# Making the rest of the messages straight from the product's PSUM bank

**Profile.** How to read it: one execution, slowest core, us unless ns; L and a number is a source line. 1 busy time by engine, 2 the same in 40 slices (tenths; PEclk the granted TensorE clock), 3 DMA queues, 4 the chain that set the end, 5 groups by cost and what they waited for, 6 DMA issues and landing times.

```text
span 132.2 us, 4059 instructions; the slowest of 8 cores (129.4 to 132.2 us)
## 1 busy us (share of the span) xinstructions
PE 109.9 (83%) x1593; PEld 102.9 (78%) x1593; DVE 95.6 (72%) x317; ACT 49.1 (37%) x116; POOL 70.6 (53%) x90
## 2 busy tenths in 40 slices
PE   6698889919989989968999978999699999986300
PEld 7586589918979989957999968999699999976200
DVE  1458999992999999994267997697448678659600
ACT  3024453513544425404344444325164454422000
POOL 0029725950546785945435856736763673682530
PEclk9999999995999999996799997569999999999555
DMA  4899150121201230121320213121302131210110
GB/s 70 187 226 268 55 170 0 33 54 33 54 0 30 57 74 15 35 52 32 79 58 5 54 41 73 30 57 31 91 5 50 38 79 41 52 40 5 45 42 5
DMA packets 20157, 7.82 MB, mean 59 GB/s; under 512 B 16546, under 2 KB 19494, under 8 KB 20134
## 3 DMA queue, kind: packets, MB, share of 16 engines
q1 hardware_dynamic: 19878, 6.99, 22.6%
q0 software_dynamic: 256, 0.52, 1.1%
HBM read 5.57 MB, written 1.90 MB: 56 GB/s over the span
## 4 chain that ended last, share of the span: by engine, by line
DVE 39%; PE 32%; issue 8%; POOL 6%; DMA 4%; SPq 2%; ACT 2%; another core or an unknown queue 2%; POOLq 1%; DVEq 0%
DVE take L915 15%; PE Z L571 11%; DVE mrest L944 6%; PE PS L549 4%; DMA adj_in<-in_adj_dram 4%; POOL out_dram L827 4%; PE Z L576 3%; PE PS L535 3%; POOL mlo L798 2%; DVE perm L885 2%; DVE uvrest L936 2%; DVE Wparts L927 2%; DVE sT L955 2%; PE PU L517 2%; DVE degdiag L870 2%
## 5 line engine op out<-in xcount | busy, mean ns | idle before, releaser
L571 PE MATMUL Z<-parts,take 128*128 128x128 bf16 x528 | 51.8, 225 | 1.0 <-DVE take L915 0.8
L798 POOL TENSOR_TENSOR mlo<-mrest 128x512 bf16<-128x512 f32 x31 | 32.6, 1052 | 35.3 <-DVE mrest L944 35.2
L571 PEld LDWEIGHTS Z<-parts,take 128*128 128x128 bf16 x528 | 40.9, 106 | 1.9 <-issue 1.5
L688 ACT ACTIVATE m<-Z 128x512 f32<-128x512 f32 (+1 forms) x48 | 26.8, 560 | 31.8 <-PE Z L576 29.7
L576 PE MATMUL Z<-ustack,CB 99*128 99x128 bf16 x154 | 35.2, 228 | 0.0
L944 DVE TENSOR_TENSOR mrest<-m 128x512 f32<-128x512 f32 x32 | 23.8, 745 | 5.3 <-ACT m L688 5.2
L915 DVE TENSOR_TENSOR take<-rank,CB 128x112 bf16<-128x112 bf16 (+9 forms) x88 | 24.7, 345 | 0.0
L535 PE MATMUL PS<-W,m 128*128 128x32 f32 (+1 forms) x96 | 17.5, 265 | 0.4 <-DVE W L929 0.4
L535 PEld LDWEIGHTS PS<-W,m 128*128 128x128 f32 x96 | 15.8, 203 | 1.3 <-DVE W L929 0.9
L549 PE MATMUL PS<-Wparts,mlo 128*128 128x96 bf16 (+3 forms) x128 | 16.4, 193 | 0.0
L549 PE MATMUL PS<-Wparts,mrest 128*128 128x96 bf16 (+3 forms) x128 | 16.0, 193 | 0.0
(11 more groups left out here) (96 smaller groups left out, 183.3 us busy)
## 6 DMA issues: line engine op xcount, KB each, us to landing
bounce<-parts SPq DMA_DIRECT2D x14, 96.0 KB, 2.1
ustack<-bounce SPq DMA_DIRECT2D x14, 96.0 KB, 2.1
CB<-in_tables_bf_dram SPq DMA_DIRECT2D x3, 352.0 KB, 6.4
ustack<-bounce SPq DMA_DIRECT2D x14, 72.0 KB, 2.4
CF<-in_tables_f_dram SPq DMA_DIRECT2D x1, 289.0 KB, 6.1
adj_in<-in_adj_dram SPq DMA_DIRECT2D x2, 128.0 KB, 3.7
x_in<-in_x_dram SPq DMA_DIRECT2D x2, 128.0 KB, 5.0
w_in<-in_L_gnn_w_dram SPq DMA_DIRECT2D x1, 256.0 KB, 5.1
```

What stands on the lines that cost most here:

```text
L571: mm(o, take[:, g, 128 * t:128 * t + 128], parts[:, s, p, D:2 * D], start=(p == 0), stop=False)
L688: nc.scalar.activation(m[:, k % 2, tiles, :], Z[q][:, 0:tiles.stop - tiles.start, :], ACT.Relu).then_inc(m_ok[q], 1)
L798: P.tensor_tensor(mlo[:, k % 2, tiles, :], rest, top(rest), ALU.subtract).then_inc(mlo_ok[q], 1)
```

**Timings so far.**

| what | us |
|---|---|
| timed runs, median of 3 | 134.09 (132.94 to 134.38) |
| profiled execution, span of the slowest core (all cores 129.4 to 132.2) | 132.2 |
| PE busy | 109.9 (83%) |
| DVE busy | 95.6 (72%) |
| POOL busy | 70.6 (53%) |
| ACT busy | 49.1 (37%) |

**Task.**

```python
for l in range(2):
    ai = jnp.einsum('bnd,od->bno', h, w1[l][:, :d])
    aj = jnp.einsum('bnd,od->bno', h, w1[l][:, d:])
    m = jax.nn.relu(ai[:, :, None, :] + aj[:, None, :, :] + b1[l])
    m = jnp.einsum('bijd,od->bijo', m, w2[l]) + b2[l]
    msg = (m * adj_mask[..., None]).sum(axis=2)
    h = h + msg
out = layernorm(x + h)
```

**Change tried.** DVE's `mrest` of a quad is made by one `scalar_tensor_tensor`, max(Z, 0) minus the top of `m`, and no longer by a subtraction of two views of `m`. The f32 operand comes from PSUM in place of SBUF; the other operand, and the wait for ACT's `m_ok`, stay. PE's next product into `Z[q]` now waits for `mrest_ok[q]` as well as for `m_ok[q]`.

```diff
                 if k:
                     pe.wait_ge(m_ok[q], k)
+                    if q < SPLIT_QUADS:
+                        pe.wait_ge(mrest_ok[q], k)
                 tiles = range(4 * q, min(4 * q + 4, TILES))
...
                 dve.wait_ge(m_ok[q], k + 1)
                 tiles = slice(4 * q, 4 * q + 4)
                 a = m[:, k % 2, tiles, :]
-                V.tensor_tensor(mrest[:, k % 2, tiles, :], a, top(a), ALU.subtract).then_inc(mrest_ok[q], 1)
+                V.scalar_tensor_tensor(out=mrest[:, k % 2, tiles, :], in0=Z[q][:, 0:4, :], scalar=0.0, in1=top(a),
+                                       op0=ALU.max, op1=ALU.subtract).then_inc(mrest_ok[q], 1)
```

**Forecast.** No single engine was taken to bound throughout: DVE paces about 20 to 60 us, PE mostly after. Of a 2.0 us tail, 0.7 to 0.9 counts, less PE's part 0.6: 134.1 - 0.6 = 133.5 us, 80% range 132.0 to 134.9.

**Outcome.** Change in run time: -2.7%.

The changed kernel takes 129.81 us (median of 4 runs, 128.91 to 130.63), the kernel before beside it 134.24 us. The ratio is 0.973, with a 95% interval of 0.967 to 0.979: 2.7% faster, about 3.6 us. In a second set of runs it was 129.80 us and 0.972 (0.968 to 0.977). In some runs the cores of one die show a lower clock and the time is some per cent longer; ratios, spans and comparable runs in this text leave such runs out, so 0.973 is not the quotient of the two medians (0.967). The slowest core's span in the profiled execution fell from 132.2 to 128.8 us; that execution took 130.63 us as a whole.

A forecast was written before the change was run, and what follows sets the result against it.

The forecast's parts named there:

- The duration of the new instruction: DVE's mrest reading PSUM: 512 columns at 1.05 ns each should take about 683 ns, so the median hardly moves.
- two other lines that read PSUM: Wparts, 661 to 678 ns for 498 columns, and a scalar_tensor_tensor, 414 ns for 256; they gave 1.05 ns a column.
- the tail: Stretched part of DVE's 32 subtractions, taken for DVE and POOL meeting at SBUF: 62 ns each, 2.0 us, should go.
- Only the stretch that DVE paces counts: From about 20 to 60 us, 12 to 15 subtractions: 0.7 to 0.9 us saved, counted as 0.6 after PE's work.
- The added wait costs nothing: PE's wait for mrest before the next product into the bank: one mrest ended 1.4 us ahead, so no cost.
- the forecast's way to end slower: Where DVE runs late, the held bank stops PE 0.1 us in each of 30 waits: 137.1 us.

**Why the prediction was wrong.**

**The main cause.** In the kernel before, DVE's subtraction had both inputs in SBUF, and when it started while POOL ran a `tensor_tensor` that reads SBUF, with more than about 0.1 us of it left, DVE stood still until POOL had finished. This made the subtraction take up to 2.26 us in place of 0.68, and cost 3.6 us per core in the mean. Read from PSUM, the same 32 instructions never take over 0.69 us. With the new form of the instruction and the new wait of PE kept, but the operand read from SBUF again, the stretches came back (up to 2.22 us) and the one comparable run took 132.4 us, within the kernel before's range (132.32 to 134.01). The changed kernel is 2.7% faster.

The Trainium skill, "SBUF — State Buffer", section "Who interferes with whom", says that a VectorE instruction with two SBUF inputs contends with a GpSimd instruction that reads SBUF, and not with one that only writes it. The rows here agree on both halves: 28 of 28 subtractions that began with over 0.05 us of POOL's `mlo` to run were stretched, 0 of 28 with one operand in PSUM, and 0 of 8 when POOL wrote zeros there without reading.

**The duration of the new instruction: right.** It was forecast at 683 ns from two other lines that read PSUM, and measured 683 in the mean, with the median nearly as before (692 and 679 on one core). The two lines were of two kinds of instruction, so a match to the nanosecond is partly luck. That the tail would go, and that it came from DVE and POOL meeting at SBUF, was right as well.

**The size of the tail: too small.** The prediction took 745 - 683 = 62 ns each, 2.0 us in all, from the page, and the page shows one core. The other seven cores lost 2.4 to 4.9 us in these instructions. At the spot where four cores have a subtraction of 2.2 us, the page's core has none; it shows DVE idle for 2.1 us ahead of another instruction there, which no run explains. Read on all cores, the tail was 3.6 us in the mean, where the forecast's sum had 2.0.

**"Only the stretch that DVE paces counts": wrong, and the step that failed most.** The prediction kept 0.7 to 0.9 us of the 2.0, since PE bounds the kernel after 60 us, and took some more off, down to 0.6. With the PSUM operand in the last eight turns alone, all behind 60 us, the kernel ran 2.2% faster than before; with the first eight alone, 2.0%. On cores with a mean clock of 0.945 or more the two halves bring 1.67 and 1.45 us, and the whole 2.8. PE's share of busy time after 60 us was high, but PE still waited for `sT`, the sums that DVE takes out of PSUM for PE's next product and which stand in DVE's order behind delayed work. In the mean of the eight cores these waits sum to 3.9 us before and 2.0 after; one of them was 1.43 us before and 0.78 after. So 0.6 us was forecast where the kernel gained 3.6.

**The granted clock: left out.** With the stretched work ahead of it, PE's wait near 79 us for DVE's `sT` was 1.43 us; without, it was 0.78. Behind the longer wait 4 of 8 cores had a granted clock of 0.5, that is 1.2 GHz, from about 81 to 88 us; behind 0.78 us none had it. Putting 0.7 us of work on DVE ahead of that `sT` in the changed kernel brought the wait to 1.47 us, and 6 of 8 cores fell to the half clock behind it; the same work placed just behind the `sT` left the wait at 0.78 us, let no core fall, and cost nothing that the ratio shows (0.973). The Trainium skill, "TensorE: Matmul & The Clock Gate", section "Part 1: The HAM clock gate (the "warmup" mystery)", says that a monitor sets this clock by how busy PE has recently been; the falls behind the longer pause agree. Of the 3.2 us that the mean core gained (129.67 to 126.47), 2.8 are there between cores with a mean clock of 0.945 or more, which leaves about 0.4 for the clock. That is an estimate: such cores of the kernel before differ by 0.7 us between two sets of runs (128.72 and 129.39).

**The added wait costs nothing: right.** On none of the eight cores does PE wait for the subtraction after the change, and the forecast's way to end slower, 0.1 us in each of 30 waits, did not happen.

**What stays open.** Six extra instructions, 3.6 us of DVE time without POOL, put at five of the places of the old stretches, brought back only 1.6 us on the mean core. So a microsecond of DVE's time has no fixed price in this kernel: its place decides. POOL lost time too: its `base`, `adjw` and `hsum` together took 15.9 us per core before and 14.6 after (the longest `base` fell from 1172 to 747 ns), and what this was worth by itself was not measured. DVE also gained outside the subtraction: its `key` and `perm`, with one input tensor each and stretched beside POOL, fell from 6.3 to 5.5 us per core as their places in time moved. And near 67 us PE paused up to 1.45 us for nothing that the profile shows, on 5 of 8 cores with the change and on 3 of 8 (up to 0.95 us) before; in a second execution of the changed kernel it was 3 of 8, up to 1.54 us. Whether the change has a part in that is open.

**What to carry to other kernels.**

When a VectorE instruction has a median near its minimum and a maximum far above it, look at what GpSimd does at its start, and on every core, since the page's core can be the mildest. If both of its inputs lie in SBUF and one of them still stands in PSUM, reading it there freed both engines here, for the price of holding the bank; see how long ahead of the bank's next write the read ends. Don't take one SBUF input for safe in every form, though: `perm`, with one input tensor, took up to 1.07 us beside POOL in place of 0.27. And don't discount a delay because another engine is busier there: follow the waits that the busier engine still has, and look at its granted clock behind the longest.

**What the runs showed of the hardware that was not expected.**

A wait of PE of 1.43 to 1.48 us was followed by the half clock on 4 of 8 cores (the kernel before) and on 6 of 8 (0.7 us of work put ahead of the `sT`), and waits of 0.78, 0.99 and 1.15 us at that place by none of 8 each. The cores that fell and those that didn't had the same wait (1.43 us on core 3, and 1.44 on core 4, which kept the full clock), so its length alone doesn't decide. Nor does what PE waits for: in the changed kernel core 3 fell as well, from 68.6 to 72.0 us, behind a pause of 1.29 us that ended for no reason the profile shows, while core 5 kept the full clock behind one of 1.45 us. Of core 3:

```profile
67.01 0.33 PE L573 MATMUL Z<-parts,take 128*128 128x128 bf16 x3 [1.29 <-issue]
...
70.00:72.00 2.00, 2.00 (x31) 2.00 (x31) 0.24 (x1) 0.60 (x1) 1.92 (x4) 0.50 0.05 9
```

And one subtraction that began 0.33 us into POOL's issue of an indirect DMA stood still through the rest of it and through the `mlo` behind it, 2.26 us in all. The issue alone did not do this. In the kernel before, 20 subtractions began within such an issue: the 16 that had no `mlo` starting within their 0.68 us kept 0.68 or 0.69, and the 4 that had one took 2.17 to 2.26. Core 3, one of the 16:

```profile
90.75 0.68 DVE L944 TENSOR_TENSOR mrest<-m 128x512 f32<-128x512 f32 x1
...
90.64 1.20 POOL L827 DMA_INDIRECT out_dram<-outs,row_of  x1 [0.17 <-issue]
```

Those four had begun ahead of the `mlo` that held them; why the one that began first had to wait there is open.
